# Four-layer gated network on one core: the last two sequences gathered one by one, and four banks for the last scores

### Which function is being tuned?

```python
# 1: x = x + tanh(g_xattn[0]) * autocorrelation(layernorm(x), ctx)
# 2: x = x + tanh(g_ffn[0]) * sparse_ffn(layernorm(x))
# 3: x = x + tanh(g_xattn[1]) * latent_attention(layernorm(x), ctx)
C_q, C_kv = Q @ Wq_d, K @ Wkv_d
CqWqk = (C_q @ W_qk).reshape(b, n, 16, 32)
scores = einsum('bnhl,bkl->bhnk', CqWqk, C_kv) / sqrt(32)
out = einsum('bhnk,bkhd->bnhd', softmax(scores), (C_kv @ Wv_u).reshape(b, nkv, 16, 32))
# 4: x = x + tanh(g_ffn[1]) * head_ffn(layernorm(x))
t = x[:, perm].reshape(b * l, 16, 32)
t = gelu(einsum('bhd,hdm->bhm', t, up))             # up: 16 x 32 x 128
t = einsum('bhm,hmd->bhd', t, down).reshape(b * l, 512)
out = t[:, argsort(perm)]
```

### What was edited?

The fourth layer's last two sequences are stored to two separate regions of DRAM and gathered separately: sequence 6 into buffers of its own (parts of tables and masks that are no longer used, and a new one) as soon as it is stored, and sequence 7 when that is stored. Pair 6 is now the whole of sequence 6, 128 columns of each of four groups, and pair 7 the whole of sequence 7. Pair 7 runs in two halves of two groups each, whose UpProj and DownProj have separate banks. The residuals of both go to a third set of buffers, from which each group is scattered. The scores of the last sequence go to four banks at once, as for the other sequences, and the copy of the queries stands ahead of the second half of pair 1's Gelu. The order of the pairs and of the filler matmuls in `last_step` is new: fillers there go from 44 to 23.

```diff
-UNITS = [(u, g, at) for u in range(2) for g in range(CT) for at in range(0, PARTS[u][1], UT)]
-EARLY = CT * PARTS[0][1] // UT
-PAIRS = len(UNITS) // 2
-EARLY_PAIRS = EARLY // 2
+UNITS = [(g, at) for g in range(CT) for at in range(0, PARTS[0][1], UT)]
+EARLY_PAIRS = len(UNITS) // 2
+PAIRS = EARLY_PAIRS + 2
...
         gathered = [[first[:, g, :] for g in range(CT)],
-                    [qT.rearrange("p c t -> p (c t)"), va, x2, x2n]]
+                    [inv[:, CT:CT + 2, :].rearrange("p n k -> p (n k)"), eq[:].bitcast(F32), key[:].bitcast(F32), spare[:]],
+                    in_halves(qT.rearrange("p c t -> p (c t)")) + in_halves(va)]
         gx, gn = [[[v.rearrange("p (k t) -> p k t", k=2)[:, k, :] for v in part] for part in gathered] for k in range(2)]
 
-
+        late = in_halves(x2) + in_halves(x2n)
+        late_rows = scratch[1].rearrange("d n -> (d n)").rearrange("(j d n) -> j d n", j=2, d=D)
...
-        up_bank = lambda w, r: bank[((2, 3, 7, 0) if w == PAIRS - 1 else (0, 1, 4, 5))[r]]
-        down_bank = lambda w: bank[1 if w == PAIRS - 1 else 6 + w % 2]
+        up_bank = lambda r: bank[(0, 1, 4, 5)[r]]
+        down_bank = lambda w: bank[6 + w % 2]
+
+
+        last_up_bank = lambda half, r: bank[((0, 1, 4, 5), (2, 3, 6, 7))[half][r]]
+        last_down_bank = lambda half: bank[(0, 4)[half]]
+
+        def parts(w):
+
+
+            if w < EARLY_PAIRS:
+                for v in (2 * w, 2 * w + 1):
+                    g, at = UNITS[v]
+                    yield (g, slice(v % 2 * UT, (v % 2 + 1) * UT), gx[0][g][:, at:at + UT], gn[0][g][:, at:at + UT],
+                           s_g[0][g])
+            else:
+                u = 1 + w - EARLY_PAIRS
+                for g in range(CT):
+                    yield g, slice(g * P, (g + 1) * P), gx[u][g], gn[u][g], s_g[u][g]
...
-        score_bank = lambda r, s: bank[r] if s < NB - 1 else bank[2 + r % 2]
...
-                    pool.indirect_dma_start(gathered[u][g], None, scratch[u], rows).then_inc(s_g[u][g].sem, 16)
-
-            def scatter(u, groups):
-                for g in groups:
-                    pool.wait_ge(*m_y.upto(0, 1 + max(v for v, unit in enumerate(UNITS) if unit[:2] == (u, g))))
-                    rows = bass.IndirectOffsetOnAxis(ap=idx[:, g:g + 1].bitcast(U32), axis=0)
-                    pool.indirect_dma_start(out[u], rows, gx[u][g], None).then_inc(s_out.sem, 16)
+                    rows = (idx_last if u == 2 else idx)[:, g:g + 1]
+                    src = (scratch[0], late_rows[0], late_rows.rearrange("j d n -> (j d) n"))[u]
+                    rows = bass.IndirectOffsetOnAxis(ap=rows.bitcast(U32), axis=0)
+                    pool.indirect_dma_start(gathered[u][g], None, src, rows).then_inc(s_g[u][g].sem, 16)
+
+            def scatter(g):
+                pool.wait_ge(*m_y.upto(0, 1 + max(v for v, unit in enumerate(UNITS) if unit[0] == g)))
+                rows = bass.IndirectOffsetOnAxis(ap=idx[:, g:g + 1].bitcast(U32), axis=0)
+                pool.indirect_dma_start(out[0], rows, gx[0][g], None).then_inc(s_out.sem, 16)
+
+            def late_scatter(g):
+                pool.wait_ge(*m_y6.upto(0, g + 1))
+                pool.wait_ge(*m_y7.upto(0, g + 1))
+                rows = bass.IndirectOffsetOnAxis(ap=idx[:, g:g + 1].bitcast(U32), axis=0)
+                pool.indirect_dma_start(out[1], rows, late[g], None).then_inc(s_out.sem, 16)
 
             def first_part():
                 pool.wait_ge(s_idx.sem, 16)
+
+                pool.wait_ge(*s_rows.upto(0))
+                pool.tensor_tensor(idx_last[:], idx[:], rows_before[:], ALU.add).then_inc(s_idx_last.sem, 1)
                 pool.wait_ge(*a_out.upto(NB - 1))
                 pool.wait_ge(*a_wTp.upto(NB - 1))
                 pool.wait_ge(*c_st.upto(NB - 3))
                 gather(0)
 
             pipeline(step, first_part)
-            scatter(0, range(1))
+            pool.wait_ge(*s_idx_last.upto(0))
+            pool.wait_ge(*b_h.upto(NB - 1))
+            pool.wait_ge(*c_st.upto(NB - 2))
+            gather(1)
+            scatter(0)
             inverse_root(3, d_ln, d_rstd, NB - 1)
-            scatter(0, range(1, 2))
+            scatter(1)
             pool.wait_ge(*c_st.upto(NB - 1))
-            gather(1)
-            scatter(0, range(2, CT))
-            scatter(1, range(CT))
+            gather(2)
+            for g in range(2, CT):
+                scatter(g)
+            for g in range(CT):
+                late_scatter(g)
...
+            def last_gelu(half):
+                w = PAIRS - 1
+                cols = slice(half * UT, (half + 1) * UT)
+                act.wait_ge(*m_up7.upto(0, half + 1))
+                for r in range(RG):
+                    if half == 0:
+                        act.wait_ge(*m_down.upto((RG * w + r - len(slots)) // RG))
+                    act.activation(hid(w, r)[:, cols], last_up_bank(half, r)[:, cols], ACT.Gelu).then_inc(m_act7.sem, 1)
...
                 latents(sc)
+                queries(sc)
                 gelu(1, 2, 4)
-                queries(sc)
                 for k in range(HG):
                     probs(k, sc)
-                for w in range(2, PAIRS):
+                for w in range(2, PAIRS - 1):
                     gelu(w, 0, 4)
+                last_gelu(0)
+                last_gelu(1)
 
             pipeline(step)
             last_step(NB - 1)
...
-            def last_scores(r):
-                s = NB - 1
-                if r == 0:
-                    pe.wait_ge(*c_qT.upto(s))
-                    pe.wait_ge(*c_keys.upto(s))
-                    pe.wait_ge(*c_v.upto(s))
-                if r >= 2:
-                    pe.wait_ge(*c_pT.upto(s, r - 1))
-                rows = slice(LKV * r, LKV * (r + 1))
-                for k in range(HG):
-                    m = pe.matmul(bank[2 + r % 2][:, k * P:(k + 1) * P], qT[rows, k, :], ckv[rows, :],
-                                  start=True, stop=True)
-                m.then_inc(c_s.sem, 1)
-
             def probs_T(k, s):
                 pe.wait_ge(*c_exp.upto(s, k + 1))
-                turn(score_bank(k, s), pr[:, k % 2].rearrange("p r t -> p (r t)"), RG, c_pTp)
+                turn(bank[k], pr[:, k % 2].rearrange("p r t -> p (r t)"), RG, c_pTp)
...
-                if w < PAIRS - 1:
-                    pe.wait_ge(*m_act.upto(w - 1, heads[-1] + 1))
-                elif halves == (0,):
-                    pe.wait_ge(*c_x3T.upto(NB - 1))
-                else:
-                    pe.wait_ge(*m_act.upto(w - 1, 1))
-                    pe.wait_ge(*m_y.upto(w - 2))
-                for v in (2 * w, 2 * w + 1):
-                    u, g, at = UNITS[v]
-                    pe.wait_ge(s_g[u][g].sem, 16)
+                pe.wait_ge(*m_act.upto(w - 1, heads[-1] + 1))
+                for g, cols, _, rhs, arrived in parts(w):
+                    pe.wait_ge(arrived.sem, 16)
                     for r in heads:
                         rows = slice(HD * r, HD * (r + 1))
-                        m = pe.matmul(up_bank(w, r)[:, v % 2 * UT:(v % 2 + 1) * UT], up[g][rows, r, :],
-                                      gn[u][g][rows, at:at + UT], start=True, stop=True)
+                        m = pe.matmul(up_bank(r)[:, cols], up[g][rows, r, :], rhs[rows, :], start=True, stop=True)
                 m.then_inc(m_up.sem, len(halves))
...
+            def last_up(half):
+
+                if half == 0:
+                    pe.wait_ge(*m_act.upto(PAIRS - 2))
+                else:
+                    pe.wait_ge(*c_x3T.upto(NB - 1))
+                    pe.wait_ge(*m_y.upto(EARLY_PAIRS - 1))
+                    pe.wait_ge(*m_y6.upto(0))
+                for g, cols, _, rhs, arrived in list(parts(PAIRS - 1))[2 * half:2 * half + 2]:
+                    pe.wait_ge(arrived.sem, 16)
+                    for r in range(RG):
+                        rows = slice(HD * r, HD * (r + 1))
+                        m = pe.matmul(last_up_bank(half, r)[:, cols], up[g][rows, r, :], rhs[rows, :],
+                                      start=True, stop=True)
+                m.then_inc(m_up7.sem, 1)
+
+            def last_down(half):
+                w = PAIRS - 1
+                pe.wait_ge(*m_act7.upto(0, RG * (half + 1)))
+                for g, cols, _, _, _ in list(parts(w))[2 * half:2 * half + 2]:
+                    for r in range(RG):
+                        m = pe.matmul(last_down_bank(half)[HD * r:HD * (r + 1), cols], down[:, RG * g + r, :],
+                                      hid(w, r)[:, cols], start=True, stop=True)
+                m.then_inc(m_down7.sem, 1)
...
             def last_step(sc):
                 turn_over(2, 6)
                 pe.wait_ge(*c_ln.upto(sc))
-                turn_over(4, 6)
+                turn_over(3, 6)
+                head_up(1, (0,))
                 attention_T(sc)
-                head_up(1)
+                head_up(1, (1,))
                 latents(sc)
                 pe.wait_ge(*b_x2.upto(NB - 1))
```

(133 more changed lines are left out.)

2 lines of the change are left out of this document (removed).

### What does the profiler show before the change?

How to read it: one execution, slowest core, us unless ns; L and a number is a source line. 1 busy time by engine, 2 the same in 40 slices (tenths; PEclk the granted TensorE clock), 3 DMA queues, 4 the chain that set the end, 5 groups by cost and what they waited for, 6 DMA issues and landing times.

```text
span 423.9 us, 7343 instructions
## 1 busy us (share of the span) xinstructions
PE 389.0 (92%) x2647; PEld 279.0 (66%) x2647; DVE 324.9 (77%) x728; ACT 211.5 (50%) x589; POOL 74.9 (18%) x99
## 2 busy tenths in 40 slices
PE   6887889999999999999999999999999899989872
PEld 3335666787678776877687678767886687655441
DVE  2857895899789978997899879987998686644511
ACT  5646511656175617471738164816571436486431
POOL 1276644100110011001100110011000310100243
PEclk9999999999999999999999999999999999999997
DMA  8865400020002001200110011101000580011251
GB/s 290 298 199 193 124 2 25 2 75 2 25 26 77 1 16 35 76 1 2 49 67 10 0 51 32 46 0 51 4 24 15 153 328 4 25 27 39 87 175 49
DMA packets 19107, 28.65 MB, mean 68 GB/s; under 512 B 1664, under 2 KB 10880, under 8 KB 19072
## 3 DMA queue, kind: packets, MB, share of 16 engines
q1 hardware_dynamic: 9552, 17.50, 12.1%
q0 software_dynamic: 1552, 6.42, 4.4%
q10 hardware_dynamic: 7968, 4.26, 3.5%
HBM read 22.02 MB, written 6.29 MB: 67 GB/s over the span
## 4 chain that ended last, share of the span: by engine, by line
PE 44%; DVE 34%; ACT 12%; issue 8%; POOL 1%; ACTq 0%; DVEq 0%; POOLq 0%
PE bank L834 9%; PE bank L718 7%; PE bank L781 6%; PE bank L814 5%; DVE ffn L1213 3%; PE bank L776 3%; ACT probs_all L590 3%; DVE eq L1198 2%; DVE kmax L1203 2%; PE bank L740 2%; DVE eq L1205 2%; DVE work L1129 2%; DVE bmax L1196 2%; PE bank L936 2%; DVE work L1141 2%
## 5 line engine op out<-in xcount | busy, mean ns | idle before, releaser
L590 ACT ACTIVATE probs_all<-bank,nsmax 128x128 f32<-128x128 f32 x128 | 45.3, 386 | 27.0 <-DVE nsmax L1234 27.0
L425 POOL TENSOR_TENSOR vare<-mv,eps 128x1 f32<-128x1 f32 x32 | 7.3, 229 | 288.3 <-DVE mv L1118 288.3
L553 ACT ACTIVATE hT_hi<-bank 128x512 fp32r<-128x512 f32 (+1 forms) x32 | 17.4, 545 | 75.3 <-PE bank L718 75.3
L834 PE MATMUL bank<-w_hi,hT_hi 128*128 128x512 f32 x112 | 35.6, 433 | 0.8 <-ACT hT_hi L553 0.6
L814 PE MATMUL bank<-w_hi,x1T_hi 128*128 128x512 f32 (+1 forms) x128 | 34.6, 392 | 0.3 <-DVE x1T_lo L1266 0.3
L834 PE MATMUL bank<-w_hi,hT_lo 128*128 128x512 f32 x112 | 31.4, 396 | 0.0
L814 PE MATMUL bank<-w_hi,x1T_lo 128*128 128x512 f32 (+1 forms) x128 | 31.3, 366 | 0.0
L834 PE MATMUL bank<-w_lo,hT_hi 128*128 128x512 f32 x112 | 31.3, 395 | 0.0
L814 PE MATMUL bank<-w_lo,x1T_hi 128*128 128x512 f32 (+1 forms) x128 | 31.2, 365 | 0.0
L781 PE MATMUL bank<-work,inv 128*128 128x512 f32 x64 | 28.9, 594 | 0.5 <-DVE work L1167 0.5
L590 ACT ACTIVATION_READ_ACCUMULATOR probs_all<-bank,nsmax 128x1 f32 x128 | 28.9, 225 | 0.0
(11 more groups left out here) (155 smaller groups left out, 866.7 us busy)
## 6 DMA issues: line engine op xcount, KB each, us to landing
probs_all<-in_w SPq DMA_DIRECT2D x8, 512.0 KB, 3.8
scratch<-probs_all ACTq DMA_DIRECT2D x14, 256.0 KB, 2.3
ctx_in<-in_ctx SPq DMA_DIRECT2D x8, 256.0 KB, 3.2
x_and_x<-in_x SPq DMA_DIRECT2D x8, 256.0 KB, 3.4
q_and_va<-in_ctx_t SPq DMA_DIRECT2D x8, 256.0 KB, 2.6
x_and_x2n<-in_w SPq DMA_DIRECT2D x3, 512.0 KB, 5.7
q_and_va<-in_w SPq DMA_DIRECT2D x3, 512.0 KB, 3.6
probs_all<-in_c2r SPq DMA_DIRECT2D x2, 448.0 KB, 7.0
```

Of the source, the lines that this page charges most:

```text
L553: act.activation(hT_hi[:, 0:n], bank[4][:, 0:n], ACT.Copy).then_inc(b_hT.sem, 1)
L590: e = act.activation(pr[:, k % 2, r, :], score_bank(k, s)[:, r * P:(r + 1) * P], ACT.Exp, bias=nsmax[:, r, k:k + 1], accum_out=sums[:, r, ...
L834: m = pe.matmul(bank[7][:], x[:, k * P:(k + 1) * P], w[:, k0 // P + k, :], start=q == 0 and j == 0, stop=q == nq - 1 and j == len(passes) - 1)
```

### How fast was the old version?

| | before |
|---|---|
| median of three runs | 426.83 us |
| profiled execution, its span | 425.76 us, 423.9 us |
| TensorE busy in the span | 389.0 us (92%) |
| VectorE, ScalarE, GpSimd busy | 324.9, 211.5, 74.9 us |
| TensorE busy from 394 to 406 us | 9.70 of 12.00 us |
| TensorE busy from 406 to 412 us | 5.65 of 6.00 us |
| TensorE busy from 412 to 418 us | 3.20 of 6.00 us |
| granted clock from 345 to 418 us | 1.00 of full |

### Did it help?

Faster: a run takes 1.6% less time than it did.

The changed kernel takes 419.27 us (four runs, 418.94 to 420.7) against 426.87 us before: a ratio of 0.984, with an interval of 0.9816 to 0.9864. That is 7.6 us by the medians and 6.8 us by the ratio, a gain of under 2% that is clear of the noise. The profiled execution took 418.94 us, with a span of 417.1 us.

What follows compares the result with a forecast made beforehand. A single chain in the last 50 us, not engine throughput, sets the end: 2.9 us (scores) plus 5.6 us (pair 3.4, fillers 2.2) is 8.5 us, less 1 us held back, giving 419.3 us, range 416.8 to 422.6.

Steps and rivals of the forecast that it cites:

- the scores: Last sequence's scores: four banks let all sixteen exponentials run on, queries copied earlier; 2.9 us off the chain.
- the fillers: Ahead of the last pair: 4 filler matmuls instead of 16, those not needed to cover the gather saving about 2.2 us.
- the 1 us held back: Set against the gains for fewer fillers, new TensorE waits on pairs 3 to 6 in the attention chain, and smaller pieces.
- the pair moved out from behind the last gather: Tail: sequence 6's pair finishes before the last gather lands, leaving one pair in halves behind it; about 3.4 us saved.
- the pacing of the scatters: At the end: four scatters stay paced by GpSimd at 1.26 us each, the last issued near 411.1 instead of 419.64.
- the store and the gather: After the last transposed copy (near 395.1): store as long as before, four gathers starting near 398.7 instead of 401.66.
- The way to the other side: Sparser TensorE work lowers its granted clock, doubling some eight 1.1 us matmul stages on the chain: 428.1 us; slower 0.04.

### Why the prediction held, and which step of it failed

The forecast was 419.3 us, within 416.8 to 422.6; measured were 419.27 us and a ratio of 0.984. That the two lie within 0.1 us is luck. The forecast added 2.9 us for the scores, 3.4 for a pair moved out from behind the last gather and 2.2 for fillers, and held back 1 us. In the same order the runs gave 3.1, 0.5 and 3.2 us: the pair fell short by 2.9 us, and the fillers' 1.0 us more and the 1 us held back made up for most of it.

**Main cause.** The gain is the sum of two nearly independent parts: the scores, and the tail behind them. Four banks for the last scores, with the order that goes with them, gave 422.66 against 425.73 us when put alone into the old kernel, 3.1 us. The rest of the change, with the old score stage put back, gave 421.58 us, 4.15 us (4.6 by its ratio to the kernel before). This second part lives on two things together, the separate gathers with their new order of pairs, and 12 fillers fewer ahead of the last pairs. With the 12 fillers put back, the changed kernel took 422.18 us, only 0.5 us less than four score banks alone. With the 12 fillers cut and the joint gather kept, the old kernel took 424.07 us, 1.7 us less. With both, and the old score stage, it is the 4.15 us. The separate gathers were not run apart from the new order of the pairs.

**Right: the scores.** The forecast took 2.9 us from the wait of ScalarE for the second pair of score banks and from the earlier copy of the queries. Alone, with the new order, this was worth 3.1 us, and every later mark in that trace moved 2.9 us together, 0.4 us of which lie ahead of the change.

**Wrong: the pair moved out from behind the last gather, put at 3.4 us.** The forecast took the distance between two DownProjs as the price of a pair, and let pair 6 run for nothing while the last sequence was stored and gathered. Sequence 6 was indeed gathered early, from 372.50 us, 29 us earlier instead of the forecast 20, but its rows were not what pair 6 waited for. Two things took most of the 3.4 us back. TensorE and ScalarE alternate over the pairs and had no such free stretch: pair 6's DownProj ended 2.44 us after pair 5's, and although pair 3's UpProj and pair 2's DownProj had moved up into the attention, the fillers began some 0.8 us later after the third residual than before. And four scatters now follow the last pair instead of two, so the last scatter is issued 3.85 us after the last residual begins instead of 2.02. Of 4.08 us saved behind the fillers, about 1.4 us were left in the trace, and 0.5 us, too small to be told from nothing, in the runs with 16 fillers on both sides. With 4 fillers on both sides and the old score stage, the separate gathers and the new order gave 2.5 us (421.58 against 424.07), as there the joint gather makes TensorE wait. The forecast named the pacing of the scatters, but counted the pair in full beside it; of the waits on the pairs it spoke only in the 1 us that it held back.

**Sized in between: the fillers, put at 2.2 us.** Cutting 16 to 4 was worth 3.2 us in the changed kernel by the ratios, 2.6 us by the trace, as no wait for gathered rows remains for them to hide. The same cut in the old kernel gave 1.7 us. In its profiled execution TensorE then stood 1.55 us for the third group's rows and the granted clock fell to 0.50; that execution took 425.07 us, 1.0 us above the median. What the separate gathers bought is in good part this, that the fillers could go at their full price.

**Wrong path: the store and the gather.** The forecast let the end follow from the start of the last gathers, put at 398.7 us. They started at 398.53, but that, too, came of two misses: the last transposed copy ended at 395.96 instead of the forecast 395.1, and the store, taken to be as long as before, landed in 2.3 us instead of 3.4. And pair 7 waited for TensorE, not for rows: it began at 404.83, right behind pair 6's DownProj and the fillers. With the result's transposes moved ahead of those pairs, the last copy began 1.0 us earlier, pair 7 began at 406.48 instead of 404.83, and the kernel took about 1.1 us more by the ratios, whose intervals overlap. The gather was not far behind: its last rows landed at about 405.1 and were read from 405.67.

**The way to the other side** was a fall of the clock. It did not come: the granted clock of the changed kernel was 1.00 up to 410 us, and its last matmul ended before 409. It did come in the profiled execution of the old kernel with 4 fillers, so the danger was real where the gather binds.

### What carries over to other kernels?

Before counting work moved off the end as saved, look at what it is moved in front of: if the engines there already alternate without a free stretch, it is paid there, and only the waits and fillers that it makes needless are gained. Work that took the place of fillers cost nothing here: with pair 3's UpProj and pair 2's DownProj moved into the attention, the stretch from the second to the end of the third residual took 23.73 us, against 23.68 with fillers there. Work cut into more pieces at the very end pays the issue of each piece; four scatters at 1.27 us each ate 1.83 us of this gain. Count filler matmuls on the chain like any other work, and measure fewer of them after each change of what they cover: cutting 12 gained 1.7 us in the median with the joint gather, 0.7 us in an execution where a wait and a lower clock followed, and 3.2 us where no wait was left.

### What did the runs show of the hardware?

A store took longer with a scatter in flight beside it. DMA issues of the kernel before, the second store of the result, with the time to landing as the last column:

```profile
scratch<-probs_all SPq DMA_DIRECT2D x1, 256.0 KB, 3.4
out_t<-work,idx POOLq DMA_INDIRECT x1, 3.9
```

and of the changed kernel, where the scatter of group 1 was issued 2.7 us ahead of the last copy instead of beside it:

```profile
scratch<-probs_all SPq DMA_DIRECT2D x1, 256.0 KB, 2.3
```

That is 1.1 us, where the forecast took the store to be as long as before. With the result's transposes moved up, the scatter again stood beside the second store (it was issued at 394.39 us, the copy began at 394.26), and the store took 3.3 us. In the changed kernel the scatter stood beside the first store instead, which took 3.2 us. In all eight kernels run here, one of the two stores had a scatter beside it and took 3.2 to 3.4 us, and the other took 2.3. That the scatter is slowed too is not shown: in the kernel before it landed in 3.9 us beside the store, and in 4.1 us when issued at 381 us with no store near. The Trainium skill, page "DMA: Bandwidth & Descriptors", section "SWDGE vs HWDGE vs iDMA", says that DMAs issued by GpSimd and by the other engines share the same 16 DMA engines, each of which alternates between their queues; these stores agree with that.

TensorE's granted clock fell to 0.50, its 1.2 GHz level, in the profiled execution of the old kernel with 4 fillers, after a stretch in which TensorE stood idle for 1.55 us behind sparse work, and the matmuls behind it took 1.22 and 1.06 us instead of 0.70 and 0.60. In the changed kernel without any filler ahead of pair 7, TensorE waited 1.36 us ahead of pair 6's DownProj and 0.79 us ahead of pair 7's second half, and the clock stayed at 1.00 while matmuls remained. The Trainium skill, page "TensorE: Matmul & The Clock Gate", section "What's actually happening", says that a monitor sets one of two clock levels by how busy the engine has lately been; both traces agree with two levels, 0.50 and 1.00, and with a fall after the sparser stretch.
